# A two-layer perceiver step on one core: next-stage weights made ready earlier, a clearing moved, and one tile's row sums moved to TensorE

## The chip, the cores and the metric

The kernel runs on 1 core of one Trainium2 chip. The metric is the device time of one execution in microseconds (us). Engines in the profile: PE is TensorE (matmuls), PEld its weight loads, DVE is VectorE, ACT is ScalarE, POOL is GpSimd, SP is SyncE, which here issues all DMAs; SPq is the time that SP spends on issuing one. All engines run their own instruction streams and wait for each other by semaphores.

## The reference

The state x is 512 tokens by 512 features, the context 8192 by 512. Two layers run one after the other, each with cross-attention to the context, a mixing step and a feed-forward step, each on the LN of x and added to x:

```
x = x + _L0_xattn_ref(_layernorm(x), ctx, ctx, ...)      # 16 heads, all 8192 keys
x = x + _L0_attn_ref(_layernorm(x), ...)                 # dynamic convolution
x = x + _L0_ffn_ref(_layernorm(x), ...)                  # ternary weights, depthwise conv, silu
x = x + _L1_xattn_ref(_layernorm(x), ctx, ctx, ...)      # causal mask: only keys 0..511 count
x = x + _L1_attn_ref(_layernorm(x), ...)                 # self-attention, ternary q, k, v, o
x = x + _L1_ffn_ref(_layernorm(x), ...)                  # silu(x Wg) * (x Wu), then Wd; int weights / 127
```

The change touches the end of `_L0_ffn_ref` and all of the second layer:

```
q = (query @ Wq.T + bq).reshape(B, T, H, D).transpose(0, 2, 1, 3)
scores = jnp.einsum('bhtd,bhsd->bhts', q, k) / np.sqrt(D)
attn = jax.nn.softmax(scores + causal[None, None], axis=-1)
out = jnp.einsum('bhts,bhsd->bhtd', attn, v)
...
gate = jnp.einsum('bsd,hd->bsh', x, wg)
up = jnp.einsum('bsd,hd->bsh', x, wu)
h = jax.nn.silu(gate) * up
return jnp.einsum('bsh,dh->bsd', h, wd)
```

## The kernel before

x stays in SBUF as four tiles of 128 tokens. Products are made in float32 precision out of a rounded format: every operand is cut into a high part (ACT casts it) and a low part (DVE or POOL subtracts the high part from the whole), and `split_product` (L35 to L43) adds three matmuls, high by high, low by high, high by low. A product of 512 tokens with a 512x512 weight takes 48 matmuls of 128x128 by 512. So before a projection can start, its weight must have been loaded by SP, cast by ACT and subtracted by DVE or POOL, and the LN of x must have been made (DVE `normalise`, L94, with one square root on ACT), turned by PE with sixteen transposes, and cut in its turn: `tokens()`, L1672 on ACT and L1713 on DVE.

The stages stand in one program order per engine. That order is written by hand; nothing schedules it. The first block holds the first layer; its last stage is `ternary_ffn` (tile prefix `tf`). There ACT makes `Silu` and `Abs` of the hidden tiles, DVE finds their maxima, scales and clips in pieces (CUTS), ACT rounds each piece to bf16 (L1380), PE multiplies with the second ternary weight and DVE adds the result to x (L1463). A barrier of all engines and a clearing of the semaphores separate the two blocks.

The second block holds `attention_layer` twice, first CROSS (prefix `xc`, and `xcp` for what only its first half needs), then SELF (`sa`, `sap`), and then `gated_ffn` (`gu` for gate and up, `gf` for what both halves share, `gd` for down). In CROSS the keys and values of the context were already made in the first layer and are only loaded: SP issues the query weight, waits for it (L1611), and then issues keys, values and the stacked keys. POOL subtracts two of the four tiles of the query weight and DVE the other two, behind the LN (L1709 to L1711); then POOL clears the last 32 rows of `ks` to one (L1653). In SELF the weights are loaded while the stage before still runs; their low parts are POOL's.

The attention itself goes over 16 units (g, t): 4 groups of 4 heads, 4 tiles of keys. For each, PE makes the scores (L2059), ACT the exponentials `probs` (L1947), PE weighs the values (L2085), and DVE adds the unit's probabilities into a running total of the group (L1997, L2001). After four units PE sums the total over the partitions with a matrix of ones (`add_up`, L2074). For the first three groups DVE reads the sums (`take_sums`, L1976), SP sends them through DRAM into a folded form, DVE inverts them (L1980), SP spreads the inverses back over the partitions (L1911), and DVE multiplies (`mix_in`, L1985). The last group is inverted in place (L2018). The output projection (`outward`) runs over the groups in the order 0, 1, last, 2, as their pairs of high and low part come in.

In `gated_ffn` twelve 128-row pieces of gate and up are made in six weight loads of 1 MB (integers). Before, SP issues the first only after the self-attention's last addition to x; ACT casts it behind the LN's root, DVE subtracts (L2220) before it cuts the tokens (L2226).

## Time and profile before

| | |
|---|---|
| median of 3 runs | 1659.45 us (1654.93 to 1659.52) |
| the profiled execution | 1659.42 us |
| its span | 1657.6 us |
| busy: PE, DVE, ACT, POOL | 1545.4, 1311.3, 1145.8, 252.4 us |
| granted TensorE clock, mean over the span | 0.951 |

The span runs from the first instruction to the last of the profiled execution. Busy time says little here, since PE is at 90% or more through the first layer and the stages of the second have limits of their own. The view that tells more is the chain of waits: followed back from the last instruction, at each step to what released it. The granted clock is 1.00 for 2.4 GHz and 0.50 for 1.2 GHz.

### The profile page before, as it was taken

How to read it: one execution, taken by the hardware profiler on the slowest of the kernel's cores; microseconds unless marked ns; L12 is line 12 of the kernel's file. 1: busy time of each engine (PE TensorE's matmuls, PEld its weight loads, DVE VectorE, ACT ScalarE, POOL GpSimd, SP SyncE). 2: the span in 40 equal slices, each digit the busy share in tenths (PEclk: the TensorE clock that was granted, in tenths of full speed). 3: DMA queues.
4: the chain of work that ended last, by engine and by line, in shares of the span. 5: the costliest groups of instructions: out<-in, count | busy, mean ns of one | idle time of the engine just before them, and what ended most of it. 6: DMA issues, size and time to landing. Idle time of an engine off the chain costs nothing. (4 is left out here: it accounts for less than half of the span.)

```text
span 1657.6 us, 23873 instructions
## 1 busy us (share of the span) xinstructions
PE 1545.4 (93%) x8206; PEld 899.1 (54%) x8208; DVE 1311.3 (79%) x3147; ACT 1145.8 (69%) x2158; POOL 252.4 (15%) x269
## 2 busy tenths in 40 slices
PE   7999999999999999999999999998966669888898
PEld 6666666666666644444444444446554435644776
DVE  4777777777777699999999999997878586598442
ACT  4666666666666699999999999974866326575431
POOL 6224322422333400000000000001000210410000
PEclk9999999999999999999999999997987759979899
DMA  7543424243434675755555555516100551540320
GB/s 214 167 141 114 153 102 153 104 151 117 139 128 152 183 175 128 176 129 125 127 125 127 128 128 138 138 34 218 71 2 0 143 126 47 135 109 26 132 93 26
DMA packets 111622, 199.84 MB, mean 121 GB/s; under 512 B 11881, under 2 KB 18057, under 8 KB 110990
## 3 DMA queue, kind: packets, MB, share of 16 engines
q1 hardware_dynamic: 111502, 198.32, 42.6%
q8 instruction: 66, 1.08, 0.3%
q14 instruction: 54, 0.44, 0.1%
HBM read 130.80 MB, written 54.71 MB: 112 GB/s over the span
## 5 line engine op out<-in xcount | busy, mean ns | idle before, releaser
L638 ACT ACTIVATE mix_probs<-l0x_bank 128x512 f32<-128x512 f32 x1024 | 508.7, 628 | 26.0 <-PE l0x_bank L709 26.0
L414 DVE CUSTOM_DVE_ANT_0 cm_above<-l0x_bank,cm_above 128x256 f32<-128x256 f32 x1024 | 372.8, 420 | 115.0 <-ACT cm_above L348 115.0
L670 DVE TENSOR_TENSOR mix_psums<-mix_psums,mix_probs 128x2048 f32<-128x2048 f32 x192 | 440.0, 2292 | 20.7 <-ACT mix_probs L638 1.3
L348 ACT ACTIVATE cm_above<-l0x_bank 128x512 f32<-128x512 f32 x512 | 279.4, 601 | 113.7 <-PE l0x_bank L459 113.6
L709 PE MATMUL l0x_bank<-l0x_qs,mix_ks 98*128 98x512 f32 x1024 | 280.1, 415 | 0.0
L709 PEld LDWEIGHTS l0x_bank<-l0x_qs,mix_ks 98*128 98x128 f32 x1024 | 182.6, 188 | 164.5 <-ACT mix_probs L638 82.4
L734 PE MATMUL l0x_bank<-mix_probs,mix_v 128*32 128x512 f32 x2048 | 246.9, 600 | 0.0
L41 PE MATMUL l0x_bank<-cm_ctx,cm_wk 128*128 128x512 f32 x816 | 223.9, 411 | 0.2 <-POOL cm_ctx L271 0.2
L41 PE MATMUL l0x_bank<-cm_wv,cm_ctx 128*128 128x512 f32 x816 | 223.9, 411 | 0.0
L41 PEld LDWEIGHTS l0x_bank<-cm_ctx,cm_wk 128*128 128x128 f32 x816 | 143.1, 188 | 56.7 <-issue 31.7
L41 PEld LDWEIGHTS l0x_bank<-cm_wv,cm_ctx 128*128 128x128 f32 x816 | 143.4, 188 | 55.7 <-issue 31.1
L459 PE MATMUL l0x_bank<-cm_k_cut,cm_q_hi 32*128 32x512 f32 x1024 | 133.3, 494 | 0.3 <-DVE l0x_mxc L414 0.3
L734 PEld LDWEIGHTS l0x_bank<-mix_probs,mix_v 128*32 128x32 f32 x2048 | 56.9, 109 | 119.6 <-issue 104.9
L459 PEld LDWEIGHTS l0x_bank<-cm_k_cut,cm_q_hi 32*128 32x128 f32 x1024 | 52.8, 182 | 93.3 <-issue 86.2
L391 POOL CAST cm_ctx<-cm_ctx_raw 128x512 fp32r<-128x512 f32 x64 | 39.2, 612 | 326.7 <-DMA cm_ctx_raw<-ctxT 326.5
L414 DVE DVE_READ_ACCUMULATOR2_ANT l0x_mxc<- 128x1 f32 x1024 | 85.0, 83 | 0.0
L1009 POOL MEMSET dw_padded<- 32x275 f32 x1 | 0.3, 317 | 550.6 <-DVE top_L L797 550.6
L393 POOL TENSOR_TENSOR cm_ctx<-cm_ctx_raw,cm_ctx 128x512 fp32r<-128x512 f32 x64 | 82.5, 1290 | 5.1
L667 DVE TENSOR_TENSOR mix_psums<-mix_probs 128x2048 f32<-128x2048 f32 x32 | 73.2, 2287 | 10.9 <-ACT mix_probs L638 10.8
L378 ACT COPY cm_v<-l0x_bank 128x512 f32<-128x512 f32 x68 | 39.9, 586 | 42.1 <-PE l0x_bank L41 42.1
L360 ACT CAST cm_k_cut<-l0x_bank 128x512 fp32r<-128x512 f32 x64 | 37.5, 586 | 39.0 <-PE l0x_bank L41 39.0
L429 DVE TENSOR_TENSOR cm_k_cut<-l0x_bank,cm_k_cut 128x512 fp32r<-128x512 f32 x64 | 43.9, 686 | 8.6 <-ACT cm_k_cut L360 8.6
(360 smaller groups left out, 1718.5 us busy)
## 6 DMA issues: line engine op xcount, KB each, us to landing
mix_ks<-ctx_keys SPq DMA_DIRECT2D x192, 256.0 KB, 4.5
ctx_keys<-cm_k_cut SPq DMA_DIRECT2D x34, 1024.0 KB, 4.4
cm_ctx_raw<-ctxT SPq DMA_DIRECT2D x34, 512.0 KB, 6.6
ctx_values<-cm_v SPq DMA_DIRECT2D x17, 1024.0 KB, 5.2
mix_v<-ctx_values SPq DMA_DIRECT2D x64, 256.0 KB, 2.7
w_raw<-L_ffn_w SPq DMA_DIRECT2D x8, 1024.0 KB, 9.6
at_ks<-ctx_keys SPq DMA_DIRECT2D x12, 256.0 KB, 9.9
gu_raw<-L_ffn_w_gate SPq DMA_DIRECT2D x3, 1024.0 KB, 5.2
```

The costliest lines, as they stand in the source:

```text
L41: ins = pe.matmul(out, w(k), x(k), start=start and n == 0, stop=stop and n == 3 * steps - 1)
L348: nc.scalar.activation(above[n % MX_SLOTS][:], bank[:, b:b + 2, HALF:], ACT.Relu).then_inc(max_cut, 1)
L378: nc.scalar.copy(v[c % 2][:, :, t, :], bank[:, 6 + t % 2, :].rearrange("p (g d) -> p g d", g=KT)).then_inc(v_n, 1)
L393: nc.gpsimd.tensor_tensor(b[1][:, k, :], raw_k, f32(b[0][:, k, :]), ALU.subtract).then_inc(cut_lo, 1)
L414: nc.vector.tensor_tensor_reduce(out=rest, in0=bank[:, b + j, 0:HALF], in1=rest, scale=1.0, scalar=-FAR, op0=ALU.add, op1=ALU.max, accum_o ...
L429: nc.vector.tensor_tensor(k_cut[c % 2][1][:, m, :], bank[:, 6 + m % 2, :], f32(k_cut[c % 2][0][:, m, 0:CHUNK]), ALU.subtract).then_inc(k_l ...
L459: ins = nc.tensor.matmul(bank[:, b + j % 2, :], q_hi[part, g, P * t:P * t + P], k_cut[c % 2][0][part, g, HALF:], start=True, stop=True)
L638: nc.scalar.activation(probs[n % NPROBS][:, j, t, :], bank[:, i % RING, :], ACT.Exp, scale=SCALE).then_inc(ring_read, 1)
L667: nc.vector.tensor_tensor(total[:], p[:, :, 0, :], p[:, :, 1, :], ALU.add).then_inc(tile_added, 2)
L670: nc.vector.tensor_tensor(total[:], total[:], p[:, :, t, :], ALU.add).then_inc(tile_added, 1)
L709: nc.tensor.matmul(bank[:, i % RING, :], ks[n % NKV][0:KROWS, j, t * P:(t + 1) * P], qs[0:KROWS, n // CHUNKS, j, :], start=True, stop=True ...
L734: ins = nc.tensor.matmul(bank[DH * j:DH * j + DH, pv, :], v[n % NKV][:, t, DH * j:DH * j + DH], probs[n % NPROBS][:, j, t, :], start=(c == ...
```

## The change

- `ternary_ffn`: SP loads the query weight of the coming cross-attention into `normed`, once the tokens are turned. ACT casts it (L1385 of the new kernel) and DVE subtracts (L1472) into the tile of the first ternary weight, which PE has done with. To let that tile outlive the stage, it is taken from a stack of its own, and the stacked queries `qs` of the second layer are now a view of it. The memset of `unmagic` goes; a tile that holds the same number is used.
- `attention_layer`, CROSS: neither load nor cast nor subtraction of a weight is left. POOL's clearing waits for the LN to be complete instead of for the weight.
- both attentions: the last unit's probabilities are not added by DVE any more; PE sums them directly in four matmuls more. The third group's sums are read by ACT, behind its last exponential, and not by DVE.
- `gated_ffn`: SP loads the first gate weight once the probabilities are free. ACT casts it first to float32 and then to the rounded format, tile by tile, ahead of the LN's root, and POOL subtracts.

```diff
@@ ternary_ffn, SP / ACT / DVE
+            sp.wait_ge(small_in, 32)
+            sp.wait_ge(turned, KT)
+            sp.dma_start(next_raw[:], rows(I["L1_xattn_Wq"])).then_inc(small_in, 16)
...
-            act.wait_ge(made, 1)
+            act.wait_ge(small_in, 48)
+            act.wait_ge(h_full, HT)
+            for k in range(KT):
+                nc.scalar.copy(next_w[0][:, k, :], next_raw[:, k, :]).then_inc(next_hi, 1)
...
+            dve.wait_ge(h_full, HT)
+            for k in range(KT):
+                dve.wait_ge(next_hi, k + 1)
+                nc.vector.tensor_tensor(next_w[1][:, k, :], next_raw[:, k, :], f32(next_w[0][:, k, :]), ALU.subtract).then_inc(next_lo, 1)
             for t in range(KT):
                 dve.wait_ge(out_full, t + 1)
...
             dve.wait_ge(added, KT)
+            dve.wait_ge(next_lo, KT)
@@ attention_layer
-            weight = (lambda i: w[i % 2]) if cfg.cross else (lambda i: w[(i + 1) % 2])
+            ready = [qs[:, i, :, :] for i in range(2)]
+            weight = (lambda i: ready) if cfg.cross else (lambda i: w[(i + 1) % 2])
...
                 if cfg.causal:
-                    pool.wait_ge(w_lo, NW * KT)
+                    pool.wait_ge(normed_n, NORM_ALL)
                     nc.gpsimd.memset(f32(ks[3 * DH:P, :, :, :]), 1.0).then_inc(ones_n, 1)
...
-                if cfg.cross:
-                    weights(0)
                 tokens()
...
-                for k in range(BY_POOL, KT):
-                    dve.wait_ge(w_hi, k + 1)
-                    nc.vector.tensor_tensor(w[0][1][:, k, :], raw[:, k, :], f32(w[0][0][:, k, :]), ALU.subtract).then_inc(w_lo, 1)
...
-                    pe.wait_ge(w_lo, KT * (i + 1))
+                    if not cfg.cross:
+                        pe.wait_ge(w_lo, KT * (i + 1))
...
+            act.wait_ge(sum_full, FIRST_GROUPS)
+            act.wait_ge(sums_stored, 16 * (FIRST_GROUPS - 1))
+            nc.scalar.copy(sums_room, bank[:, SUMS, :]).then_inc(sums_read, 1)
             act.wait_ge(mixed_n, 1)
...
-                else:
+                elif u < len(UNITS_L) - 1:
                     dve.wait_ge(tile_summed, u)
...
-                pe.wait_ge(tile_summed, KT * (g + 1))
+                pe.wait_ge(tile_summed, KT * (g + 1) - (g == LAST_GROUP))
...
+                if g == LAST_GROUP:
+                    u = len(UNITS_L) - 1
+                    q0 = first_query(UNITS_L[u][1])
+                    pe.wait_ge(ring_read, HPG * (u + 1))
+                    for j in range(HPG):
+                        ins = nc.tensor.matmul(bank[DH * j:DH * j + DH, SUMS, q0:], keep["ones"][:, 0:DH], probs[u % NB][:, j, q0:],
+                                               start=False, stop=True)
@@ gated_ffn
-                after(sp, done)
+                after(sp, keep["probs_free"])
                 for i, (n, c) in enumerate(LOADS):
-                    if i >= 2:
-                        sp.wait_ge(w_lo, KT * (i - 1))
+                    if i == 2:
+                        after(sp, done)
+                        sp.wait_ge(first_n, KT)
+                    elif i > 2:
+                        sp.wait_ge(w_lo, KT * (i - 2))
...
+                for k in range(KT):
+                    pool.wait_ge(w_hi, k + 1)
+                    nc.gpsimd.tensor_tensor(w[0][1][:, k, :], first[:, k, :], f32(w[0][0][:, k, :]), ALU.subtract).then_inc(first_lo, 1)
...
+                after(act, keep["probs_free"])
+                act.wait_ge(w_in, 16)
+                for k in range(KT):
+                    nc.scalar.copy(first[:, k, :], raw[0][:, k, :]).then_inc(first_n, 1)
+                    act.wait_ge(first_n, k + 1)
+                    nc.scalar.copy(w[0][0][:, k, :], first[:, k, :]).then_inc(w_hi, 1)
+                after(act, done)
                 act.wait_ge(normed_n, NORM_EPS)
                 nc.scalar.activation(stats[2][:, 1, :], stats[2][:, 0, :], ACT.Sqrt).then_inc(rooted, 1)
-                weights(0)
```

On DVE, from the ternary layer's last addition (`top_x<-tf_ps_b`) into the start of the cross-attention, the order before was

```order
L1463 SCALAR_TENSOR_TENSOR top_x<-tf_ps_b,tf_q,top_x 128x512 x4
L2321 UNCONDITIONAL_BRANCH
L1705 UNCONDITIONAL_BRANCH
L101 BN_STATS xcp_st<-top_x 128x6 x4
L105 BN_AGGR xcp_mv<-xcp_st 128x2 x4
L107 TENSOR_SCALAR xcp_root<-xcp_mv 128x4
L110 RECIPROCAL xcp_root<-xcp_root 128x4
L113 TENSOR_SCALAR top_O<-top_x,xcp_mv,xcp_root 128x512 x4
L1711 TENSOR_TENSOR xcp_w<-xc_room,xcp_w 128x512 x2
L1716 TENSOR_TENSOR xcp_side<-xc_bank,xcp_side 128x4x128 x4
L1726 MEMSET xc_mx 128x512 x2
L1739 TENSOR_TENSOR xc_v<-xc_v,xcp_bias_v 128x512 x4
```

and with the change it is

```order
L1472 TENSOR_TENSOR w_q<-tf_normed,w_q 128x512 x4
L1475 SCALAR_TENSOR_TENSOR top_x<-tf_ps_b,tf_q,top_x 128x512 x4
L2369 UNCONDITIONAL_BRANCH
L1721 UNCONDITIONAL_BRANCH
L101 BN_STATS xcp_st<-top_x 128x6 x4
L105 BN_AGGR xcp_mv<-xcp_st 128x2 x4
L107 TENSOR_SCALAR xcp_root<-xcp_mv 128x4
L110 RECIPROCAL xcp_root<-xcp_root 128x4
L113 TENSOR_SCALAR top_O<-top_x,xcp_mv,xcp_root 128x512 x4
L1729 TENSOR_TENSOR xcp_side<-xc_bank,xcp_side 128x4x128 x4
L1739 MEMSET xc_mx 128x512 x2
L1752 TENSOR_TENSOR xc_v<-xc_v,xcp_bias_v 128x512 x4
```

The subtractions of the query weight have moved from behind the LN to in front of the ternary layer's additions (there are four now, where DVE had two of them and POOL two), and the tokens' subtractions follow the LN directly.

On PE and on DVE at the end of the self-attention: the last weighing and the sums (PE, `sa_bank<-...,top_ones`) were

```order
L2074 MATMUL sa_bank<-sa_sum_room,top_ones 32x512 x4
L2059 MATMUL sa_bank<-at_qs,at_ks 128x512 x8
L2085 MATMUL sa_bank<-sa_probs,sa_v 32x512 x16
L2074 MATMUL sa_bank<-top_O,top_ones 32x512 x4
L41 MATMUL sa_bank<-sa_wo,sa_q_hi 128x512
L41 MATMUL sa_bank<-sa_wo,sa_q_lo 128x512
```

and are now

```order
L2092 MATMUL sa_bank<-sa_sum_room,top_ones 32x512 x4
L2076 MATMUL sa_bank<-w_q,at_ks 128x512 x8
L2110 MATMUL sa_bank<-sa_probs,sa_v 32x512 x16
L2092 MATMUL sa_bank<-top_O,top_ones 32x512 x4
L2099 MATMUL sa_bank<-sa_probs,top_ones 32x512 x4
L41 MATMUL sa_bank<-sa_wo,sa_q_hi 128x512
L41 MATMUL sa_bank<-sa_wo,sa_q_lo 128x512
```

One row of four matmuls has come in behind the last sums, ahead of the output projection. On DVE the last unit's addition and the third reading of the sums (`sa_mx<-sa_bank`) stood ahead of the multiplication by the spread inverses (`sa_k_lo<-sa_nm,sa_k_lo`):

```order
L1997 TENSOR_TENSOR top_O<-sa_probs 128x2048
L2001 TENSOR_TENSOR top_O<-top_O,sa_probs 128x2048
L1976 COPY sa_mx<-sa_bank 128x512
L2001 TENSOR_TENSOR top_O<-top_O,sa_probs 128x2048
L1985 TENSOR_TENSOR sa_k_lo<-sa_nm,sa_k_lo 128x512
L2012 TENSOR_TENSOR sa_q_lo<-sa_k_lo,sa_q_hi 128x512
L1980 RECIPROCAL sa_folded<-sa_folded 128x16
```

and now

```order
L2014 TENSOR_TENSOR top_O<-sa_probs 128x2048
L2018 TENSOR_TENSOR top_O<-top_O,sa_probs 128x2048
L2002 TENSOR_TENSOR sa_k_lo<-sa_nm,sa_k_lo 128x512
L2029 TENSOR_TENSOR sa_q_lo<-sa_k_lo,sa_q_hi 128x512
L1997 RECIPROCAL sa_folded<-sa_folded 128x16
```

Both are gone from DVE's order; the reading stands on ACT, behind the last exponentials.

On ACT from the self-attention's last casts into the gated layer the order before was

```order
L1962 CAST sa_q_hi<-sa_k_lo 128x512
L1963 ACT_TABLE_LOAD
L1963 ACTIVATE top_root_table<-top_ones 128x1
L2176 UNCONDITIONAL_BRANCH
L2189 ACTIVATE gu_root<-gu_root 128x4
L2186 CAST gu_w<-gu_raw 128x512 x4
L2193 CAST gu_xt<-gu_ps_t 128x4x128 x4
L2186 CAST gu_w<-gu_raw 128x512 x4
```

and now

```order
L1980 ACTIVATE top_root_table<-top_ones 128x1
L2215 UNCONDITIONAL_BRANCH
L2229 CAST gu_first<-gu_raw 128x512
L2231 CAST gu_w<-gu_first 128x512
L2229 CAST gu_first<-gu_raw 128x512
L2231 CAST gu_w<-gu_first 128x512
L2229 CAST gu_first<-gu_raw 128x512
L2231 CAST gu_w<-gu_first 128x512
L2229 CAST gu_first<-gu_raw 128x512
L2231 CAST gu_w<-gu_first 128x512
L2234 ACTIVATE gu_root<-gu_root 128x4
L2237 CAST gu_xt<-gu_ps_t 128x4x128 x4
```

The four casts of the first gate weight have become eight and stand ahead of the root (`gu_root`), where they had stood behind it.

## Rows read from the trace of the kernel before

**Rows 1.** Chain of waits, cross-attention's start (start us, us, what ended last).
```profile
1306.49 1.67 ACT xcp_w L1666 x3
1308.18 2.60 DVE xcp_w L1711 x2
1310.78 2.40 DVE xcp_side L1716 x4
1313.32 14.07 PE xc_bank L41 x48
```

**Rows 2.** Chain of waits, second layer: starts of stages, projections behind them.
```profile
1400.63 6.58 PE xc_bank L41 x27
...
1414.46 3.66 PE sa_bank L1799 x16
...
1419.60 24.03 PE sa_bank L41 x102
...
1517.13 12.98 PE sa_bank L41 x48
...
1530.91 5.21 DMA gu_raw<-L_ffn_w_gate
...
1541.75 14.20 PE gu_ps_g L41 x48
...
1555.95 11.20 PE gu_ps_u L41 x48
```

**Rows 3.** Timeline (start, us, engine, line, operation, idle before), cross-attention's start, PE and POOL.
```profile
1304.17 3.67 PE L1799 MATMUL xc_bank<-top_ident,top_O 128*128 128x128 f32 x16 [8.14 <-DVE top_O L113]
...
1307.26 2.97 POOL L1637 TENSOR_TENSOR xcp_w<-xc_room,xcp_w 128x512 fp32r<-128x512 f32 x2 [6.20 <-ACT xcp_w L1666]
...
1310.84 6.92 POOL L1653 MEMSET at_ks<- 32x8192 f32 x1 [0.61 <-DVE xcp_w L1711]
```

**Rows 4.** Timeline, ternary layer's end, ACT and DVE.
```profile
1278.28 0.72 ACT L1380 ACTIVATE tf_hq<-tf_h,tf_unmagic 128x512 bf16<-128x512 f32 x1 [9.45 <-DVE tf_h L1460]
...
1295.41 2.73 DVE L1463 SCALAR_TENSOR_TENSOR top_x<-tf_ps_b,tf_q,top_x 128x512 f32<-128x512 f32 x4 [4.76 <-PE tf_ps_b L1497]
```

**Rows 5.** Timeline, cross-attention's end, SP, DVE and PE.
```profile
1392.76 1.72 SPq L1911 DMA_DIRECT2D xc_nm<-xc_inverses  x4
...
1396.06 0.69 DVE L1985 TENSOR_TENSOR xc_k_lo<-xc_nm,xc_k_lo 128x512 f32<-128x512 f32 x1 [0.90 <-DMA xc_nm<-xc_inverses]
...
1397.50 0.47 PE L41 MATMUL xc_bank<-xc_wo,xc_q_hi 128*128 128x512 f32 x1 [1.22 <-DVE xc_q_lo L2012]
```

**Rows 6.** Timeline, self-attention's end, all engines.
```profile
1508.42 4.03 ACT L1947 ACTIVATE sa_probs<-sa_bank 128x512 f32<-128x512 f32 x8 [0.38 <-PE sa_bank L2059]
...
1509.88 1.71 SPq L1911 DMA_DIRECT2D sa_nm<-sa_inverses  x4
...
1509.98 3.64 PE L2085 MATMUL sa_bank<-sa_probs,sa_v 128*32 128x512 f32 x32
...
1510.69 2.29 DVE L2001 TENSOR_TENSOR top_O<-top_O,sa_probs 128x2048 f32<-128x2048 f32 x1
...
1512.89 0.68 DVE L1976 COPY sa_mx<-sa_bank 128x512 f32<-128x512 f32 x1
...
1515.83 1.07 PE L2074 MATMUL sa_bank<-top_O,top_ones 128*32 128x512 f32 x8 [2.21 <-DVE top_O L2001]
...
1518.60 1.71 SPq L1911 DMA_DIRECT2D sa_mx<-sa_inverses  x4
```

**Rows 7.** Timeline, gated layer's start, ACT and PE.
```profile
1534.17 0.20 ACT L2189 ACTIVATE gu_root<-gu_root 128x4 f32<-128x4 f32 x1 [8.87 <-DVE gu_root L107]
...
1535.31 3.65 PE L2249 MATMUL gu_ps_t<-top_ident,gu_normed 128*128 128x128 f32 x16 [5.22 <-DVE gu_normed L113]
```

**Rows 8.** Windows: us, then busy PE, PEld, DVE, ACT, POOL; granted clock, DMA.
```profile
1418.00:1419.00 1.00, 0.11 (x1) 0.00 (x0) 0.84 (x2) 0.58 (x1) 0.00 (x0) 0.96 0.98 377
```

**Rows 9.** The page's DMA issues: size and median us to landing.
```profile
w_raw<-L_ffn_w SPq DMA_DIRECT2D x8, 1024.0 KB, 9.6
```

More of the change, by code:

```diff
@@ L1402, in _ @@
             factors(q1, KT, w1.mean_abs[:])
-            nc.vector.memset(unmagic[:], -MAGIC).then_inc(made, 1)
             for t in range(KT + 1):
@@ L1648, in _ @@
                     pool.wait_ge(masked, 2)
-                for i in range(0 if cfg.cross else 1, NW):
+                for i in range(1, NW):
                     weights(i)
                 if cfg.causal:
-                    pool.wait_ge(w_lo, NW * KT)
+                    pool.wait_ge(normed_n, NORM_ALL)
                     nc.gpsimd.memset(f32(ks[3 * DH:P, :, :, :]), 1.0).then_inc(ones_n, 1)
@@ L1803, in _ @@
                 for i, name in enumerate(names):
-                    pe.wait_ge(w_lo, KT * (i + 1))
+                    if not cfg.cross:
+                        pe.wait_ge(w_lo, KT * (i + 1))
                     pe.wait_ge(side_lo, KT)
@@ L2148, in gated_ffn @@
             hid = s.sb("hid", [P, 2, TOK], F32)
+            w_up = [s.sb(f"w1{i}", [P, KT, PIECE], F32R) for i in range(2)]
+            s.sb("under_probs", [P, UNDER_PROBS], F32)
+            raw = [s.sb(f"raw{i}", [P, KT, PIECE], mybir.dt.int32) for i in range(2)]
+            w = [[s.sb(f"w0{i}", [P, KT, PIECE], F32R) for i in range(2)], w_up]
+            first = s.sb("first", [P, KT, PIECE], F32)
             ps_t = s.psum("ps_t", [P, KT, 512])
```

51 lines of the change are left out of this document (30 added, 21 removed).

## The prediction

> **What bounds the kernel now.** I read the page first, then the chain of waits, then the timeline at the four places that the change touches, then the table of short windows for the granted clock. The profiled execution has a span of 1657.6 us and a time of 1659.42, 1.8 us around the span; the median of the runs shown is 1659.45, so sums made against the profile can be set against the median as they stand. The first layer fills the span up to about 1300 us, and of it the change touches only idle time. Behind it the chain runs through short handovers, and four of them matter.
>
> At the start of the cross-attention the chain is: load of the query weight, its cutting into a high and a low part, the tokens' cutting, and then the 48 projection matmuls at 1313.32 [rows 1]. PE's sixteen transposes had begun at 1304.17 [rows 3], so 9.15 us lie between them and the first projection. At the start of the self-attention, where the weight is ready, the same distance is 1414.46 to 1419.60, 5.14 us [rows 2]. At the end of the self-attention DVE adds the last tile of probabilities, PE sums over partitions (1515.83) [rows 6] and the output projection starts at 1517.13 [rows 2]. At the start of the gated layer the first weight's load is issued at 1530.91 and the first matmul stands at 1541.75 [rows 2], 6.44 us behind the start of the transposes [rows 7].
>
> **The change, part by part.**
>
> *Query weight one stage ahead.* The load (1 MB) goes out as soon as the tokens are turned, before the stage's 128 first matmuls, into a tile that the stage has done with; nothing else of size is loaded then, so it is there long before it is cast. ACT gets four casts of 128x512, 2.2 us (three such take 1.67 in [rows 1]), in front of its rounding casts, where it idles 9.45 us [rows 4]. DVE gets four subtractions with two SBUF operands. I take 0.65 us each, 2.6 us, in front of its last additions, where it idles 4.76 us waiting for PE [rows 4]. So 2.2 us of that cover is left. If each took 1.3 us, as the two in [rows 1] did (2.60 for two), it would be 5.2 us and the stage would end 0.4 us later. I take 0. The dropped memset of one column is off the path.
>
> *Start of the cross-attention.* What goes is the weight's load, its cutting and the wait for it. What is late next is the LN and the tokens. LN ends as before, since nothing in it waited for the weight, so the transposes stay at 1304.17, and by the distance of the self-attention the matmuls start at 1304.17 + 5.14 = 1309.31: 4.01 us earlier. SP passes the removed wait and issues keys, values and the stacked keys some 5 us earlier; they are wanted only after the projections. The clearing of 32 rows on POOL, which began at 1310.84 and took 6.92 us, now begins behind the LN, near 1305.5, and ends near 1312.4; it is wanted by the scores, long after. It now lies beside the tokens' subtractions. Before, it lay beside them as well: 2.40 us for the four [rows 1, 3], no slower than elsewhere. Bounds for this term: 4.0 us if the pattern of the self-attention holds, 1.6 if each of the four subtractions were held up by another 0.6. I take 4.0.
>
> *Sums of the last tile.* In the cross-attention the output projection starts at 1397.50, behind a multiplication at 1396.06 that waited for a DMA (the queue's issues 1392.76 plus 1.72, so landing 1.58 us after the last issue) [rows 5]. The change does not touch that DMA, so the start stays. Twelve matmuls at full clock take 12/48 of 11.20 us [rows 2], 2.80, which ends at 1400.30; the chain has the next at 1400.63 [rows 5]. This stall goes, because ACT, now in front of DVE with the third group's sums, starts their chain some 0.6 us earlier: 0.33 us.
>
> In the self-attention PE ends its last weighing at 1509.98 + 3.64 = 1513.62, and DVE's second to last addition ends at 1510.69 + 2.29 = 1512.98 [rows 6]. Now the sums can start at 1513.62 and no longer wait for DVE's reading of the third sums (1512.89) and its last addition, as long as the one before it, 2.29 us. They take 1.07 us as before and as much again for the four added matmuls, so they end near 1515.76. The multiplication that feeds the first high/low pair needs the DMA issued by 1509.88 + 1.71 = 1511.59 [rows 6]; with the lag of 1.58 us it starts at 1513.2, and the pair is ready at about 1514.5. PE is last: the projection starts at 1515.76, 1.37 us earlier. Its 48 matmuls took 12.98 us against 11.20 at full clock [rows 2]: 1.78 us went to the half clock, which was granted when PE had stood idle between 1513.62 and 1515.83 [rows 6]. That idle time is gone, so I expect the full clock. Against this stands a stall of about 0.4 us behind the first twelve, for the second group's pair comes only about 0.6 us earlier than before: ACT is through with its exponentials at 1508.42 + 4.03 = 1512.45 and copies the third sums until about 1513.0, where DVE was done at 1513.57 [rows 6], and all behind it on the queue moves by that. Together 1.37 + 1.78 - 0.40 = 2.75 us; lower bound 1.0 (half clock all the same), upper 3.15.
>
> *First weight of the gated layer.* SP's last spreading DMAs run from 1518.60 for 1.7 us [rows 6], now about 0.6 earlier; then the load goes out at 1519.7 and lands at 1524.9, by the 5.21 us of [rows 2]. ACT makes eight casts with waits between; at 0.55 us a cast [rows 1] and a little for the wait I take 1.2 us a pair, done near 1529.8. The LN's root would now be due at 1534.17 - 2.75 = 1531.4 [rows 7], so 1.6 us are left. POOL's subtractions follow ACT's pace at no more than 1.5 us each [rows 3]; the last ends near 1531.3, long before the first matmul. The distance from transposes to matmuls falls from 6.44 to 5.14: 1.30 us. Bounds: 0 if ACT comes 1.3 us or more past its cover, 1.30 otherwise.
>
> The sum is 4.01 + 0.33 + 2.75 + 1.30 = 8.4 us.
>
> **The clock.** The three restarts with projections behind them do not cost the same. In the cross-attention and the gated layer the 48 matmuls take 14.07 and 14.20 us against 11.20, so 2.9 and 3.0 us at the half clock [rows 1, 2]; it came back late in the stretch. In the self-attention the granted clock rose in the window 1418 to 1419, with only the transposes ahead, and 102 matmuls took 24.03 us, where 102/48 of 11.20 is 23.8: nothing lost [rows 2, 8]. All stages now reach these points at other moments. Bounds: 5.9 us won if all three had the luck of the self-attention, 3.1 lost if all cost 3.0 (9.0 - 5.9). I do not expect that luck again where it was; I take 1.2 us lost in all.
> The Trainium skill, "TensorE: Matmul & The Clock Gate", Part 1, says that the gate runs freely and doesn't start with the kernel, so the same kernel sees it at another phase from run to run. The three runs of before, 1654.93 to 1659.52, can't show the cause but allow it; by that rule this term is a draw in every run.
>
> So 1659.4 - 8.4 + 1.2 = 1652.2 us.
>
> **Rivals.**
> 1. *The clock gives it back.* All three restarts cold (3.1 us lost) and the half clock also in the self-attention's output projection (1.8 us): 1659.4 - 8.4 + 4.9 = 1655.9. For it: two of three restarts were cold. Against it: PE has no idle time left before that projection.
> 2. *The load ahead comes late and ACT holds back the LN.* Loads of 1 MB took up to 9.6 us in another stage [rows 9]. Then ACT would be done at 1519.7 + 9.6 + 4.9 = 1534.2 and the root 2.8 us late: 1655.0. Against it: no other transfer is in flight there, and the same load took 5.21.
> 3. *Slower: DVE and POOL get in each other's way.* In [rows 1, 3] two DVE subtractions beside two of POOL took 1.3 us each, twice the 0.60 of the tokens' four. If every DVE operation beside POOL doubled, the tokens beside the clearing would cost 2.4 us more, and the LN of the gated layer, beside the new subtractions of POOL, up to 4.4 more (1530.91, when x is done and the load goes out, to the transposes at 1535.31 [rows 2, 7]). With all restarts cold that is 1659.4 - 8.4 + 6.8 + 3.1 = 1660.9; it decides once the contention costs over 5.3 us. Against it: the subtractions of the tokens, one operand in PSUM, ran at full speed beside the clearing, and POOL should be done before the normalising, due near 1531.8.
> The Trainium skill, "SBUF — State Buffer", section "Who interferes with whom", says that a Vector instruction with two SBUF inputs contends with a GpSimd instruction that reads SBUF and not with one that only writes it, and that one in a two-port mode (a copy, cast or tensor_scalar from SBUF to SBUF) shuts GpSimd out for its whole length, and the other way round. The 1.3 us of [rows 1] agree for two SBUF inputs; no row before shows a normalising beside POOL. By that rule the clearing costs nothing, and of the gated layer only the normalising could be caught, by one subtraction of POOL: at most 1.5 us, and the sum would be 1653.7.
> 4. *It doesn't do what it says.* DVE's subtractions in the ternary layer run past their cover and something unseen (keys or values on the queue) ends the wait in the cross-attention: the 4.0 us shrink to 0 and 1656.2 is left.
>
> **How the numbers follow.** Forecast 0.64 (own range 1649 to 1655), rival 1 0.16, rival 2 0.06, rival 3 0.04, rival 4 0.06, and 0.04 for a gain beyond the bounds taken. The low end, 1648.5, is the full sum with 2.5 us won by the clock; the high end, 1657.0, takes in rivals 1, 2 and 4. A measurement of this kernel can tell about 0.3%, 5 us, from no change: faster needs under 1654.5. That is most of the forecast's range and little of the rivals': faster 0.70, same 0.26, slower 0.04.
>
> **What would show it.** Right: projections of the cross-attention 5.1 us behind the transposes; nothing later than 1298.1 at the ternary layer's end; no idle time on PE before the self-attention's output projection, and that at full clock; the gated layer's first matmul 5.1 us behind its transposes, the root waiting for DVE and not for ACT. Wrong: a DVE subtraction of 1.3 us in the ternary layer, ACT's casts ending behind the LN's third step, a wait for keys or values behind the cross-attention's projections, or a stage that loses to the half clock what it won at its start.

## The result, and the profile after

The changed kernel takes 1646.49 us (median of 4 runs, 1642.97 to 1649.10) where the kernel before takes 1659.44 beside it (4 runs): a ratio of 0.9927, 95% interval 0.9899 to 0.9956. It is faster by 0.7%, and by more than forecast: the median lies 2 us below the low end of the stated range, 1648.5. The profiled execution took 1648.81 us with a span of 1646.7 and a mean granted clock of 0.954. One run of a kernel below (p_gate) took 2131.33 us at a mean granted clock of 0.644 and is left out everywhere.

The chain of waits of the changed kernel (start us, us, what ended last), at the places of [rows 1, 2]:

```profile
1299.96 3.69 PE xc_bank L1812 x16
1303.67 0.59 ACT xcp_side L1693
1304.29 0.70 DVE xcp_side L1729
1305.04 12.91 PE xc_bank L41 x48
...
1389.21 3.04 PE xc_bank L41 x12
1392.28 6.58 PE xc_bank L41 x27
...
1406.11 3.66 PE sa_bank L1812 x16
...
1411.25 26.81 PE sa_bank L41 x102
...
1528.15 3.66 PE gu_ps_t L2292 x16
...
1533.20 13.10 PE gu_ps_g L41 x48
1546.30 10.91 PE gu_ps_u L41 x48
```

The cross-attention's weight is gone from the chain. From the transposes to the first projection it is 5.08 us (1299.96 to 1305.04) where it was 9.15. That is nearly the distance at the self-attention, which is 5.14 in both kernels. In the gated layer the same distance fell from 6.44 to 5.05. The twelve and the 27 matmuls of the cross-attention's output projection now join (1389.21 + 3.04 = 1392.25). The 48 of `gu_ps_u` take 10.91 us where they took 11.20 in [rows 2]. The projections behind two of the three restarts are shorter than in [rows 1, 2], 12.91 against 14.07 and 13.10 against 14.20; those behind the third are longer, 26.81 against 24.03.

The timeline of the changed kernel (start, us, engine, line, operation, idle before), where [rows 3, 4, 6, 7] stood:

```profile
1286.28 2.49 DVE L1472 TENSOR_TENSOR w_q<-tf_normed,w_q 128x512 fp32r<-128x512 f32 x4
1291.20 2.73 DVE L1475 SCALAR_TENSOR_TENSOR top_x<-tf_ps_b,tf_q,top_x 128x512 f32<-128x512 f32 x4 [2.43 <-PE tf_ps_b L1510]
...
1301.41 6.92 POOL L1671 MEMSET at_ks<- 32x8192 f32 x1 [4.55 <-DVE top_O L113]
1301.73 0.69 DVE L1729 TENSOR_TENSOR xcp_side<-xc_bank,xcp_side 128x512 fp32r<-128x512 f32 x1 [0.45 <-ACT xcp_side L1693]
...
1505.38 3.64 PE L2110 MATMUL sa_bank<-sa_probs,sa_v 128*32 128x512 f32 x32
1507.65 0.67 ACT L1968 COPY sa_mx<-sa_bank 128x512 f32<-128x512 f32 x1
1508.64 0.69 DVE L2002 TENSOR_TENSOR sa_k_lo<-sa_nm,sa_k_lo 128x512 f32<-128x512 f32 x1 [0.43 <-DMA sa_nm<-sa_inverses]
1508.84 1.04 PE L2092 MATMUL sa_bank<-top_O,top_ones 128*32 128x512 f32 x8
1509.70 1.04 PE L2099 MATMUL sa_bank<-sa_probs,top_ones 128*32 128x512 f32 x8
1510.67 0.50 PE L41 MATMUL sa_bank<-sa_wo,sa_q_hi 128*128 128x512 f32 x1
...
1513.53 0.68 DVE L2042 TENSOR_TENSOR sa_q_lo<-sa_k_lo,sa_q_hi 128x512 fp32r<-128x512 f32 x1
1514.26 0.50 PE L41 MATMUL sa_bank<-sa_wo,sa_q_hi 128*128 128x512 f32 x1 [0.52 <-DVE sa_q_lo L2042]
...
1521.71 4.98 POOL L2213 TENSOR_TENSOR gu_w<-gu_first,gu_w 128x512 fp32r<-128x512 f32 x4 [46.46 <-ACT gu_w L2231]
1527.01 0.20 ACT L2234 ACTIVATE gu_root<-gu_root 128x4 f32<-128x4 f32 x1 [1.95 <-DVE gu_root L107]
1527.46 1.92 DVE L113 TENSOR_SCALAR gu_normed<-top_x,gu_mv,gu_root 128x512 f32<-128x512 f32 x4
```

Read one by one: the four subtractions of the query weight took 2.49 us, and DVE idled 2.43 us for PE before its last additions even so, where it had idled 4.76. The first of the tokens' subtractions, beside POOL's clearing, took 0.69 us. In the self-attention PE's weighing ended at 1509.02, the sums began at 1508.84 and the projection at 1510.67, with no idle time of PE in between, where 2.21 us of it had stood. The twelfth matmul of the projection started at 1513.34 and ended at 1513.74, and the next waited until 1514.26 for the second group's pair. POOL was done at 1526.69, before the normalising began, and the root waited for DVE and not for ACT.

### The profile page after: what moved, and what is told of

Its sections match the earlier page's. It is cut to its first block and busy times, and to the rows that moved or that the text cites. A ratio compares the mean times of both kernels' runs of the same rounds, so it can differ in the third digit from the quotient of the medians.

```text
span 1646.7 us, 23912 instructions
## 1 busy us (share of the span) xinstructions
PE 1542.1 (94%) x8224; PEld 895.8 (54%) x8224; DVE 1304.1 (79%) x3140; ACT 1149.8 (70%) x2164; POOL 254.4 (15%) x271
## 3 DMA queue, kind: packets, MB, share of 16 engines
q8 instruction: 66, 1.08, 0.3%
```

## The experiments

All experiments are built on the kernel before or on the changed one. The kernel before ran beside them each time, and all are compared with those runs. Its time in four such series: 1655.18 us (29 runs, 1653.05 to 1659.09), 1655.87 (11), 1655.12 (12, 1653.42 to 1659.70), and 1657.75 (one run). So the 1659.4 of the forecast's base lay at the high end of what this kernel takes.

My theory, once the result was known (A): the three parts bring what was forecast, and the rest is the clock, in the first layer above all, where the profiles of before and after differ by 4.4 us in the convolution stage, which no edit touches. The rivals: (B) the change itself speeds that stage up, and the parts bring more than forecast because each makes the next one's wait shorter.

**The changed kernel again, and its three parts alone.**

```diff
c_after:  the changed kernel
p_query:  kernel before, and only
+ sp.dma_start(next_raw[:], rows(I["L1_xattn_Wq"]))      # in ternary_ffn
+ nc.scalar.copy(next_w[0][:, k, :], next_raw[:, k, :])
+ nc.vector.tensor_tensor(next_w[1][:, k, :], next_raw[:, k, :], f32(next_w[0][:, k, :]), ALU.subtract)
- weights(0)                                             # in CROSS; clearing behind the LN
p_sums:   kernel before, and only
+ nc.scalar.copy(sums_room, bank[:, SUMS, :])            # third group's sums, on ACT
+ nc.tensor.matmul(bank[...], keep["ones"][:, 0:DH], probs[u % NB][:, j, q0:], start=False, stop=True)
p_gate:   kernel before, and only the part of gated_ffn
```

> The changed kernel once more, nothing edited. In its first profile it lay 10.8 us under the kernel before, of which 4.4 us arose in the convolution stage, where both kernels have the same instructions. Theory A (the clock draws afresh in every execution): the mechanisms give 8.0 us (4.1 in the cross-attention, 2.6 in the self-attention's end, 1.4 in the gated layer) and the rest changes from run to run; over five rounds the gain is 8 to 10 us, and a new profile shows another length of the convolution stage, 1135.4 to 1212 or 1216. Theory B (the change itself, by where the tiles lie or by the earlier load, makes the first layer shorter): the convolution stage ends at 1212.0 again and the gain is 12 to 13 us in each round.

> The kernel before with the query weight's part alone (load, cast and subtraction in the ternary layer, the tile of the first ternary weight used for the stacked queries, POOL's clearing behind the LN). Theory A: the projections of the cross-attention start 5.1 us behind the transposes, 4.1 us gained there, and 4 us in the median, give or take 2 for the clock. Theory B: this is the only part that touches the first layer's block, so the 4.4 us of the convolution stage come with it in every execution: 8.5 us in the median.

> The kernel before with the sums' part alone (last unit summed by TensorE, third sums read by ScalarE). By the trace of the changed kernel the self-attention's output projection starts 1.9 us earlier and is 0.7 shorter, and the cross-attention's end gains nothing: 2.6 us. Theory A: 2.6, give or take 2 for the clock, and the convolution stage ends at 1212 or 1216 by chance. Theory B: 2.6, and the convolution stage ends at 1216.4 as in the kernel before.

> The kernel before with the gate weight's part alone. The gated layer's first matmul should stand 5.1 us behind its transposes instead of 6.4: 1.3 to 1.4 us. Theory A: 1.4, give or take 2 for the clock, the convolution stage ending at 1212 or 1216 by chance. Theory B: 1.4, the convolution stage ending at 1216.4.

| kernel | median us (range, runs) | ratio (95%) | under the 1655.18 beside it |
|---|---|---|---|
| c_after | 1645.43 (1643.92 to 1649.93, 5) | 0.9946 (0.9934 to 0.9958) | 9.75 |
| p_query | 1651.18 (1649.79 to 1654.35, 11) | 0.9981 (0.9973 to 0.9990) | 4.00 |
| p_sums | 1653.33 (1651.36 to 1656.02, 11) | 0.9983 (0.9974 to 0.9993) | 1.85 |
| p_gate | 1654.10 (1649.93 to 1656.70, 11) | 0.9993 (0.9984 to 1.0003) | 1.08 |

(The ratios are made pair by pair within a round and so are nearer to 1 than the quotients of the medians.) Alone, the parts bring 6.9 us together by their medians; in one kernel they bring 9.75. By the ratios it is 7.1 against 8.9, and that difference is smaller than the intervals of the four ratios taken together, so the times alone don't show that the parts help each other. The interval of p_gate holds 1. The order of the parts is the forecast's (4.01, 3.08, 1.30). That the sum of the parts falls short of the whole is taken up below.

**The kernel before, unedited, profiled again.** If the convolution stage's 4.4 us were the change's, an unedited kernel would keep ending that stage late.

> The kernel before, nothing edited, one more profile. Theory A (the clock draws afresh in every execution): the convolution stage, which ended at 1216.4 in the first profile, ends anywhere between 1211 and 1216.5, and the rest of the span follows; the time lies between 1653 and 1659. Theory B (the change shortens the first layer): it ends at 1216.4 again.

> As before_l1, a third profile of the same kernel. Theory A: another end of the convolution stage within 1211 to 1216.5, and other lengths of the 48 projection matmuls in the cross-attention and the gated layer (11.2 to 14.6 us). Theory B: 1216.4, and 14.1 and 14.2 us.

They took 1653.65 and 1656.05 us. PE's work in that stage ended at 1210.4 and 1213.8 us, where it had ended at 1216.4 in the profile of before and 1212.0 in that of after. Still, by then eight profiles of kernels with the query-weight part had ended it by 1212.0 us and of five without only one. Four more profiles were taken of kernels without the part:

> The kernel before, unedited, profiled once more; read is the end of PE's work in the convolution stage. So far eight profiles of kernels with the query-weight part ended it at 1210.1 to 1212.0 us, five without it at 1210.4, 1213.8, 1213.9, 1213.9 and 1216.4. Theory A, the end is drawn at every execution alike for all kernels: over this look and the three beside it, half or more end by 1212.5. Theory C, kernels with the query-weight part meet the clock in a better place there: at most one of the four ends by 1212.5.

> The same kernel again: theory A, each look an even chance or better of an end by 1212.5 us; theory C, one in five.

> The kernel before with the sums part alone, whose edit begins 80 us behind the convolution stage: the same two chances (theory A an even chance or better of an end by 1212.5 us, theory C one in five).

> The kernel before with the gated layer's part alone: the same two chances (theory A an even chance or better of an end by 1212.5 us, theory C one in five).

```diff
before_l3, before_l4:  the kernel before, unedited
sums_l2:               p_sums unedited
gate_l2:               p_gate unedited
```

They took 1653.43, 1654.96, 1650.10 and 1653.22 us, and the stage ended at 1210.5, 1211.7, 1210.2 and 1210.15 us: all four by 1212.5. That is what theory A (for this stage) asked for, and the rival that such an early end needs the query-weight part falls. A weaker form of it is not excluded: eight of eight profiles with the part ended the stage by 1212.0 us, and five of nine without. PE's first row of the stage, the first row of the next stage and windows ahead of and inside the convolution stage (us; busy PE, PEld, DVE, ACT, POOL with counts; granted clock; DMA) in the profile of before,

```profile
1130.31 3.65 PE L1227 MATMUL dc_ps_a<-top_ident,dc_normed 128*128 128x128 f32 x16 [6.55 <-DVE dc_normed L113]
...
1217.37 2.47 DVE L101 BATCH_NORM_STATS2 tf_st<-top_x 128x6 f32<-128x512 f32 x4 [0.23 <-DVE top_x L1218]
```
```profile
576.00:582.00 6.00, 6.00 (x22) 1.74 (x22) 4.95 (x3) 4.63 (x10) 0.00 (x0) 0.72 1.07 210
...
1137.00:1140.00 3.00, 3.00 (x9) 2.35 (x8) 3.00 (x3) 1.56 (x2) 3.00 (x3) 0.50 1.10 408
1152.00:1158.00 6.00, 6.00 (x30) 5.78 (x29) 1.55 (x3) 3.04 (x6) 0.00 (x0) 0.50 0.31 75
```

in the third further profile of the same kernel (before_l3),

```profile
1128.84 3.59 PE L1227 MATMUL dc_ps_a<-top_ident,dc_normed 128*128 128x128 f32 x16 [6.55 <-DVE dc_normed L113]
...
1211.45 2.47 DVE L101 BATCH_NORM_STATS2 tf_st<-top_x 128x6 f32<-128x512 f32 x4 [0.23 <-DVE top_x L1218]
```
```profile
576.00:582.00 6.00, 6.00 (x29) 2.63 (x29) 4.88 (x3) 6.00 (x13) 0.00 (x0) 1.00 1.07 211
...
1137.00:1140.00 3.00, 3.00 (x14) 2.42 (x13) 3.00 (x5) 0.03 (x1) 1.88 (x2) 1.00 1.00 415
1152.00:1158.00 6.00, 5.32 (x25) 3.06 (x25) 4.28 (x8) 3.60 (x7) 0.00 (x0) 0.94 1.04 394
```

and in the changed kernel's first profile (after), whose stage began at 1130.30:

```profile
1137.00:1140.00 3.00, 3.00 (x15) 2.41 (x14) 3.00 (x3) 1.56 (x2) 3.00 (x3) 1.00 1.07 394
1152.00:1158.00 6.00, 6.00 (x25) 4.26 (x23) 2.84 (x6) 3.23 (x6) 0.00 (x0) 0.79 0.96 334
```

The same program, and PE at the half clock in both windows inside the stage in one execution (9 matmuls in the first) and at the full clock or near it in the other (14). Between the two ends lie 5.9 us, all of it ahead of the first edit: 1.5 us were there when the stage began (1130.31 against 1128.84), and 4.45 arose in the stage. From 576 to 582 us the first ran at a mean granted clock of 0.72 and the second at 1.00; the eight profiles with that fall began the stage at 1129.9 to 1130.5 us and the nine without it at 1128.6 to 1129.4. The 4.4 us between before and after arose in the stage as a whole, since both began it at 1130.3. In all 17 profiles it took one of three lengths, whatever the kernel: 81.4 to 81.7 us in 13, 83.4 in three (before_l2, p_sums, p_gate), and 86.1 in that of before alone.

With the stage's end as a common mark this difference drops out, though not those of the stages behind it. From the mark to the end of the span the kernel before took 440.4 to 441.4 us in five profiles (441.1 on average), and the changed kernel 434.8, 431.5 and 432.8 in three (433.0): 8.1 us less on average, and 5.6 to 9.9 from pair to pair. The kernels with one part took 438.0 (p_query), 440.3 and 438.1 (p_sums, sums_l2) and 440.3 and 441.1 (p_gate, gate_l2), and those without one 436.7 (no_sums, below) and 434.6 (no_gate).

Piece by piece (us, averages of those five profiles and three, read from their timelines; in order of time, and what differs by 0.1 or less is left out):

| stretch | before | changed | forecast of the difference |
|---|---|---|---|
| cross-attention, transposes to projections | 9.02 | 5.01 | -4.01 |
| its 48 projections | 13.83 | 12.44 | in the clock term |
| from there to its scores | 32.19 | 31.86 | none |
| its scores | 33.1 | 34.3 | none |
| self-attention, 102 projections | 24.03 | 25.99 | in the clock term |
| from there to its scores | 31.7 | 31.9 | none |
| self-attention, end of the scores to end of the output projection | 20.01 | 17.50 | -2.75 |
| gated layer, transposes to projections | 6.48 | 5.05 | -1.30 |
| its first 48 projections | 14.04 | 13.42 | in the clock term |
| from there to the end | 101.6 | 100.5 | none |

So the larger terms of the forecast brought what they should or nearly, and two changes that it did not have came near to cancelling: 1.1 us longer in the cross-attention's scores, and 1.1 us shorter behind the gated layer's first 48 projections. The second goes with the gated layer's part: the 48 matmuls with a piece of the up weight took 10.91 to 10.94 us in all eight profiles with that part and 11.20 in all nine without (11.08 against 11.36 for the third piece, to the end of its last matmul), and from the last matmul to the end it was 7.1 us against 7.4. The part also lays the tiles of this stage elsewhere in SBUF; which of its edits brings this was not tried.

**Leaving one part out.** If the parts add up (A), leaving one out costs what was forecast for it; if each needs the others (B), more.

```diff
after_r2:  the changed kernel
no_sums:   the changed kernel, and
- nc.scalar.copy(sums_room, bank[:, SUMS, :]).then_inc(sums_read, 1)
- elif u < len(UNITS_L) - 1:
+ else:                                                  # DVE adds the last unit again
no_gate:   the changed kernel with the old gated_ffn
- after(sp, keep["probs_free"])
+ after(sp, done)
```

> The changed kernel again, as the yardstick for the three that run beside it on the same chip: 8.5 to 10 us under the kernel before, single executions from 1643 to 1650.

> The changed kernel without the sums' part (last unit added by VectorE, third sums read by VectorE, as before). Theory A (the parts add, the clock is drawn afresh): 2.6 us slower than the changed kernel, give or take 1.5; its output projection in the self-attention starts 7.1 us behind the last scores instead of 5.2. Rival (the parts need each other, since the three parts alone gave 4.0, 1.9 and 0.5 us, 6.4 together, where all three gave 9.7): 4 to 5 us slower.

> The changed kernel without the gate weight's part. Theory A: 1.4 us slower than the changed kernel, give or take 1.5; 6.4 us from the gated layer's transposes to its first matmul instead of 5.1. Rival (the parts need each other): 3 us slower or more.

after_r2 took 1644.66 us (1643.09 to 1648.68, 6 runs; ratio 0.9933, 0.9916 to 0.9949), no_sums 1648.70 (1647.58 to 1653.06, 7; 0.9958, 0.9942 to 0.9974) and no_gate 1647.62 (1646.67 to 1649.63, 6; 0.9949, 0.9934 to 0.9964). So leaving out the sums costs 4.0 us and leaving out the gated layer's part 3.0, both more than forecast and nearer to B's numbers. The intervals of the ratios reach into each other, so B is not shown by the times alone, and the query weight's part was not left out by itself. The gated layer's 3.0 need no help between the parts: 1.5 us is its distance (6.56 against 5.05) and 1.0 the matmuls with the up weight and the end (101.56 against 100.56 from the first 48 projections on). The profile of no_sums shows what the first is made of. Its timeline at the end of the self-attention:

```profile
1501.65 3.64 PE L2099 MATMUL sa_bank<-sa_probs,sa_v 128*32 128x512 f32 x32
...
1505.87 2.28 DVE L2015 TENSOR_TENSOR top_O<-top_O,sa_probs 128x2048 f32<-128x2048 f32 x1
...
1508.21 1.94 PE L2088 MATMUL sa_bank<-top_O,top_ones 128*32 128x512 f32 x8 [2.92 <-DVE top_O L2015]
...
1510.07 0.80 PE L41 MATMUL sa_bank<-sa_wo,sa_q_hi 128*128 128x512 f32 x1
```

PE waited 2.92 us for DVE's addition, and the eight sums behind that idle time took 1.94 us where they took 1.07 in [rows 6]: here the clock had fallen before them (the mean granted clock was 0.69 from 1507 to 1509 and 0.50 from 1509 to 1511), there after them. So the part took away not one wait but a wait and the clock's fall behind it. Where that fall lands changes little in all: the output projection behind the slow sums took 11.96 us and the one behind the fast sums 12.97, and from the end of the scores to its end it was 20.31 and 20.04 us. Of the 4.0 us, 2.8 lie there (20.31 against 17.53 in after_r2) and 0.3 at the end of the cross-attention (16.59 against 16.29); the rest is the sum of gains and losses in stretches that the edit doesn't touch.

**PE kept busy through the LN.** If what is left behind the restarts is the clock's, PE should be given work there. In both attentions and the gated layer PE transposes the identity into a spare bank while DVE makes the LN, and again between the tokens' transposes and the projections:

```diff
+ def keep_busy(nc, pe, spare, ident, normed_n):
+     for i in range(KT):
+         pe.wait_ge(normed_n, i + 1)
+         for _ in range(4):
+             nc.tensor.transpose(spare, ident[:], ident[:])
+     pe.wait_ge(normed_n, NORM_EPS)
+     for _ in range(3):
+         nc.tensor.transpose(spare, ident[:], ident[:])
```

> The changed kernel with TensorE kept busy in the three restarts: 19 transposes of the identity into a free bank beside each LN of the second layer, and 5 more between the real transposes and the first projection, waiting on nothing that comes late. Theory A: the clock is granted in full before the first projection; the 48 projection matmuls take 11.2 to 12 us instead of 12.9 in the cross-attention, and as much less in the self-attention and the gated layer: 3 to 6 us under the changed kernel, about 1641. Rival (the clock has nothing to do with it, the matmuls wait for operands): nothing gained, or the added transposes delay the real ones by up to 1 us in each place: 1645 to 1649.

> The changed kernel with TensorE kept busy in the three restarts, now beside the changed kernel on the same chip. By its first profile against the two of the changed kernel it needs 1.6 us less from the LN to the end of the projections in the cross-attention, 2.3 to 3.4 in the self-attention and 2.8 in the gated layer, 7 us, of which 1 to 3 were given back in the maxima and the self-attention's output projection. Theory A: 3 to 5 us under the changed kernel in the median. Rival (what is won at a restart is lost at the next stage): no difference, within 1 us.

The two series gave 1644.38 us (1638.78 to 1646.29, 6 runs; ratio 0.9929, 0.9913 to 0.9944) and 1640.31 (1639.71 to 1644.14, 5; 0.9909, 0.9891 to 0.9926), the second 4.35 us under after_r2, which ran beside it. The changed kernel did not run beside the first, whose ratio is no better than after_r2's 0.9933, and the intervals of all three reach into each other. The profiles are clearer: from the common mark to the end this kernel took 427.5 and 427.6 us, where the changed kernel's three took 431.5 to 434.8. It is the fastest of all here. The windows show how the time was won: first the changed kernel (after_r2), then the same with PE kept busy (busy_r2), at the starts of the three stages.

```profile
1299.00:1301.00 2.00, 1.99 (x10) 1.99 (x11) 1.54 (x4) 0.59 (x1) 0.55 (x1) 0.50 0.90 329
...
1405.00:1408.00 3.00, 1.65 (x8) 1.25 (x6) 2.51 (x4) 1.74 (x3) 0.00 (x0) 0.50 0.59 219
1408.00:1412.00 4.00, 3.86 (x10) 3.14 (x11) 0.97 (x2) 1.83 (x4) 1.07 (x1) 0.57 0.27 102
...
1525.00:1528.00 3.00, 1.67 (x8) 1.27 (x6) 2.52 (x5) 2.47 (x5) 0.00 (x0) 0.50 0.00 0
1528.00:1532.00 4.00, 3.93 (x9) 3.14 (x10) 2.42 (x5) 2.64 (x4) 0.00 (x0) 0.50 0.10 15
```

```profile
1299.00:1301.00 2.00, 2.00 (x21) 2.00 (x20) 1.76 (x5) 0.96 (x2) 0.45 (x1) 1.00 0.89 315
...
1405.00:1408.00 3.00, 3.00 (x14) 2.40 (x14) 0.71 (x2) 0.40 (x1) 0.00 (x0) 1.00 0.48 188
1408.00:1412.00 4.00, 4.00 (x19) 3.23 (x18) 0.85 (x1) 3.94 (x8) 3.64 (x3) 1.00 0.00 0
...
1525.00:1528.00 3.00, 2.09 (x9) 1.72 (x10) 3.00 (x6) 2.98 (x5) 0.00 (x0) 1.00 0.00 0
1528.00:1532.00 4.00, 4.00 (x19) 3.22 (x18) 0.26 (x1) 0.96 (x3) 0.00 (x0) 1.00 0.61 187
```

The windows 1408:1412 and 1528:1532 hold 19 matmuls at the full clock against 10 and 9. The 48 projections of the gated layer took 11.46 us against 14.28, and they began 3.85 us behind their transposes and not 5.05, since the transposes too ran at the full clock. The end of the self-attention gave some of it back: from the end of the scores to the end of the output projection it took 19.07 and 20.93 us in the two profiles of this kernel, against 17.53 in after_r2. DVE idled 3.36 and 3.58 us there for the DMA of `sa_folded`, where it idled 1.68 in after_r2; busy_r2 first, then after_r2:

```profile
1504.06 0.25 DVE L2011 RECIPROCAL sa_folded<-sa_folded 128x16 f32<-128x16 f32 x1 [3.58 <-DMA sa_folded<-sa_sums]
```
```profile
1506.46 0.25 DVE L1997 RECIPROCAL sa_folded<-sa_folded 128x16 f32<-128x16 f32 x1 [1.68 <-DMA sa_folded<-sa_sums]
```

So the 4.35 us are what is left of more.

## Why the prediction was wrong

**The step that failed is the base, and with it the clock term.** The forecast took the profiled execution, 1659.42 us, as what the kernel takes, because three runs stood about it, and subtracted from there. Two of those three runs and the profile lay high: over 52 later runs the medians are 1655.1 to 1655.9. Of the 5.7 us between the forecast of 1652.2 and the measured 1646.49, the base holds 4.2 (1659.4 against 1655.2) and the clock term 1.2 (taken as lost at the restarts, where the profiles show about nothing). The profile's excess has a place: the untouched convolution stage ended at 1216.4 us in it and at 1210.4 to 1213.8 in four later profiles, and behind that mark it took 441.2 us, as they did. The other high runs have no trace. Three of the four runs of the kernel before beside the result took 1659.4 or more, and of 53 later ones only three; why that series lay so high stays open. The prediction said of the first layer that the change touches only its idle time, which is right, and gave its clock no term, which is where it failed: a stage that a change doesn't touch still differs between two executions. The times said so in advance: 1654.93 to 1659.52 for one kernel is 4.6 us, more than half of the forecast gain, and the forecast used it as an argument about the three restarts alone. The Trainium skill, "TensorE: Matmul & The Clock Gate", Part 1, which the prediction cited, says that the gate runs freely and that one kernel meets it at another phase from run to run. The five profiles of the unedited kernel agree, with 1210.4 to 1216.4 us for one stage's end. The prediction applied this to three stretches alone. With the base at 1655.2 the same sum is 1655.2 - 8.4 = 1646.8 without a clock term, against the measured 1646.49, 1645.43 and 1644.66. That it comes so near is in part luck, since the two unforecast changes in the table above, 1.1 us each, nearly cancel.

**The clock at the restarts.** Forecast: 1.2 us lost. The 48 projections of the cross-attention took 14.07, 13.45, 13.71, 13.88 and 14.09 us in five profiles of before and 12.91, 12.91 and 11.52 in three of after, 1.4 us less on average; those of the gated layer 14.20, 13.61, 14.03, 14.23, 14.13 against 13.10, 12.87, 14.28, which is 0.6 less; and the 102 of the self-attention 24.03 each time against 26.81, 25.65, 25.50, which is 2.0 more. Together about nothing. That the luck of the self-attention would not stay was right. That the other two would gain instead was within the bounds and not in the value taken.

**Cross-attention's start, 4.01 forecast.** 9.15 us from transposes to projections became 5.08 in the profiles of before and after: 4.07. In the second further profile of before the distance was only 8.17 and in the third 9.54, and in the kernels with another part alone 7.97 to 9.40, so the term is a draw of its own between 2.9 and 4.5, and 4.01 lies in it. Right.

**Cover in the ternary layer, 0 forecast.** Right: the subtractions took 0.62 us each, with POOL idle, where the two beside POOL's in [rows 1] took 1.30, and DVE still waited 2.43 us for PE.

**Cross-attention's tail, 0.33 forecast.** From the end of the scores to the end of the output projection five profiles of before took 16.35 to 16.48 us, and six with the sums part 15.98 to 16.85, 16.2 on average: 0.2 us, with the changed kernel's first profile against it. There the last DMA that spreads the inverses was issued 1.64 us behind the end of the scores, where it was 0.97 to 1.18 in the five other profiles with the part; it took no longer to land (1.62 us to the multiplication at 1387.77, 1.58 in [rows 5]). Right in kind, too small to be sure of.

**Self-attention's tail, 2.75 forecast.** From the end of the scores to the end of the output projection: 19.85 to 20.16 us in five profiles of before, and 17.44 to 17.53 in six with the sums part (three of them of the changed kernel). So 2.3 to 2.7, about 2.5, the most repeatable number here. Of its terms the start gained 1.85 (7.07 to 5.22) and not 1.37, since the 16 sums run closer than two times 1.07 (1508.84 to 1510.67 in the timeline); the full clock came as forecast; and the stall behind the first twelve was 0.69 us and not 0.40 (the twelfth and the thirteenth matmul start 0.92 us apart, the others 0.23). The 48 took 12.26 us in all.

**Gated layer, 1.30 forecast.** 6.44 to 5.05 us: 1.39. Right, for the distance. ACT had 1.95 us of cover left at the root. The part brought another 1.1 us behind the first 48 projections, which the sum put at nothing.

**Rivals.** Clock: neither gave back nor lost as a whole. Late load: it went out at 1515.11 and the casts began at 1520.27, as forecast in length (the 9.6 us of [rows 9], taken as the most that such loads took, is their median). Contention of DVE and POOL: 0.69 us for the tokens beside the clearing, and POOL done 0.8 us before the normalising; the Trainium skill, "SBUF — State Buffer", "Who interferes with whom", says that a GpSimd instruction that only writes doesn't hold up Vector here. The trace agrees: 0.69 us, and 0.69 as well for the same subtraction in the self-attention of before (at 1418.76), with POOL idle. Not doing what it says: excluded by the 5.08.

**Whether the parts help each other** was no question of the prediction and became one: 6.9 us alone, 9.75 together, and 5.4 against 8.1 behind the common mark. One number in the profiles would account for much of it. From the first to the start of the 96th projection matmul, the self-attention took 22.2 us in all five profiles of the kernel before, wherever they started (1413.6 to 1419.6), and 23.6 to 23.9 in every kernel with one part alone or one left out (p_query, p_sums, p_gate, sums_l2, gate_l2, no_sums, no_gate), and 23.7 to 25.0 with all three. So each part alone pays some 1.5 us there, three times 1.5, and the whole pays it about once: 5.4 + 3.0 = 8.4. It is the clock: in before_l3 it was back ahead of the first projection at 1413.73, in gate_l2 not for 3 us behind the first at 1415.24. The windows, before_l3 first:

```profile
1415.00:1417.00 2.00, 2.00 (x10) 1.64 (x9) 0.00 (x0) 1.15 (x3) 0.39 (x1) 1.00 0.01 5
```
```profile
1415.00:1417.00 2.00, 1.76 (x4) 1.49 (x5) 1.06 (x3) 0.00 (x0) 0.00 (x0) 0.50 0.59 223
1417.00:1419.00 2.00, 2.00 (x7) 1.54 (x6) 0.00 (x0) 1.77 (x4) 1.01 (x1) 0.66 0.00 0
```

Filling the LN gap took it away (22.2 in busy and busy_r2). It is not the only such number: the cross-attention's scores took 32.9 to 33.3 us in before's five profiles and 34.25 to 34.44 in the ten with one part, two or three. Against it, the 48 projections there took 0.5 to 1.0 us less with any part alone than on average before. Why the unedited kernel escapes the 1.5 us five times out of five, while p_gate and gate_l2, whose edit begins behind this place, do not, was not settled, and that this is the whole of the difference was not tried by itself.

## What to carry to other kernels

Before a sum is made against a profiled execution, ask whether that execution is the kernel's usual one: compare its time with the lowest runs and not with a median of three, and give the untouched stages a clock term too. To compare two profiles, line them up at the end of the last stage that no edit touches, and read the gain behind that mark, stretch by stretch and over several profiles: here it was 8.1 us on average and 5.6 to 9.9 from pair to pair. A sum that comes out right can hold terms that cancel. And where a gap in PE's work must stay, cheap transposes into a spare bank had the clock at 1.00 by the first projection; behind the mark they brought 5.4 us on average, more than the largest single part of this change.

## What the runs showed of the hardware

- One unedited kernel on one core ran from 1653.05 to 1659.70 us. Of 5.9 us between two of its profiles 4.45 arose in a single stage (86.1 against 81.65 us), where the granted clock was 0.50 in windows of one execution and 1.00 and 0.94 in the same ones of the other.
- The sixteen transposes ahead of a stage's projections did not bring the clock up there: in the changed kernel (after_r2), at the gated layer, they stood at 1523.0 to 1526.7 and the clock was 0.50 from 1528 to 1532 us and 0.81 from 1532 to 1538. With 19 transposes of the identity ahead of them and 5 behind, it was 1.00 when the projections started, in all three stages of busy and of busy_r2.
- A small DMA on the way of the sums took longer in the two profiles with PE kept busy than in any other: from the issue of the self-attention's last `sa_folded` to the inversion that waits for it, 3.18 and 3.49 us, and 1.54 to 1.72 in the other 15. What held it up was not looked into.
